# A GRU and an FHN oscillator in one loop: GRU products spread over four stages, linear terms and gate inputs laid in PSUM by ScalarE, 47 in place of 53 VectorE operations a step

## The chip, the cores and the metric

One Trainium2 chip, 8 cores. Each core runs the same program on its own 8 of the 64 batch rows; nothing is exchanged between cores. The metric is the device time in microseconds (us) of the slowest core. The kernel before takes 488.26 us (median of 3 runs, 487.9 to 490.2).

## The reference

The input `x` has 64 batch rows, 64 time steps and 512 features. Two recurrences run over time.

```python
# GRU over x, first state cond
r = sigmoid(x @ W_ir + b + h @ W_hr + b')
z = sigmoid(x @ W_iz + b + h @ W_hz + b')
n = tanh(x @ W_in + b + r * (h @ W_hn + b'))
h = (1 - z) * n + z * h;      x1 = x + h
# FHN oscillator driven by x1, one classical Runge-Kutta (RK4) step per time step
dq = q - q**3 / 3 - p + x1 + tanh(q) @ coupling.T + bias
dp = 0.08 * (q + 0.7 - 0.8 * p)
q, p = clip(rk4(q, p)), ...;  out = x1 + q
```

So a time step has three 512x512 products with `h` for the GRU, and four products with `tanh(q)`, one for each stage of RK4. Each stage needs the `q` of the stage before.

## The kernel before, in words

Features lie on the 128 partitions in KC = 4 groups; a core's state is a tile of 128 x (4 x 8). Every float32 product is made of float16 parts: weights and state are split in a high and a low part, the matmuls with low weights and those with high weights write neighbouring columns of one PSUM slot (the HI and LO columns overlap), and the two 8-column results are added afterwards. A product of 512x512 is 16 tiles of two matmuls (32 moving columns each), 32 matmuls.

The GRU runs one time step ahead of the oscillator, in the gaps of its chain. The engines are programmed by hand: each has its own list of instructions in program order and waits on semaphores. An instruction that waits holds all that follow it on its engine.

- **TensorE** (`step`, L316). A stage (`stage`, L268) is 16 matmuls with low weights, which need the high part of `tanh(q)` (`th_done`, in two halves), and then 16 with high weights, which also need the low part (`tl_done`, two halves). `cur_sum` tells when half 0 and half 1 of the sums are there. All are on L275. After stage 0 come the 32 matmuls of the reset gate (`reset_sums`), after stage 1 the update gate's (`update_sums`), after stage 2 none, after stage 3 the candidate's (`candidate_sums`), which start the GRU step after. Those are L249 and L251. The input products of the second half of `x` are 12 rows of 12 matmuls with 256 columns (`late_input_row`, L227); one goes between stages 2 and 3 of every other time step, from t = 3, 24 steps in all. The program is a loop of two time steps: 12 rounds with a row and 18 without. At its end `forget` takes three semaphores down.
- **VectorE** (L769 to L842), 53 operations a time step. In each stage: square and cubic of `q` (L683, L689), the low part of the tanh in two halves (`low_tanh`, L669: needs ScalarE's float32 tanh), `add_base` (adds the linear terms), and then for both halves `add_low` (reads the LO columns of PSUM) and `next_q` (reads the HI columns, gives the next `q`). All multiply-adds are on L589. Between them stand clip, the linear terms (`add_term`), `drive` and `first_sum`, and of the GRU: four operations for the reset gate and the state's side of the candidate in stage 1, two for the update gate in stage 2, `keep` between the two `next_q` of stage 2, `new_h` after them, `low_h` in stage 3.
- **ScalarE** (L454 to L488), 31 operations. In each stage `tanh(n)`: for each half one ACTIVATE to float16 (L409, what TensorE waits for) and one to float32 (L410, for `low_tanh`). Between them copies scaled by a constant (L367), three gates: `reset_gate` after stage 1's tanh, `candidate` and `update_gate` after stage 2's; the high part of `h` (L371); and every other step a row of gate inputs (L386).
- **GpSimd** (L557 to L584): sums of the terms for `p` and for the linear parts of stages 2 and 3 (L493), the two operations of the candidate's input (`reset_state`, `candidate_input`, L541), `state_less_candidate`, `residual` (x1), `output`. In each of the first four time steps it also splits a quarter of the second half of `x` in float16 parts (L521 to L525).

The order of the GRU's part on ScalarE, VectorE and GpSimd before:

```python
tanh(4*t + 1); next_p_term(t, 2, q[1]); lin_term(3, 1, q[0]); lin_term(3, 2, q[1])
reset_gate(t + 1)
tanh(4*t + 2); next_p_term(t, 3, q[2])
candidate(t + 1); update_gate(t + 1)
tanh(4*t + 3)
```

## Time and profile before

| what | value |
|---|---|
| time of the profiled execution | 488.29 us |
| its span, first to last instruction, slowest core (core 0) | 486.5 us |
| spans of the 8 cores | 483.7 to 486.5 us |
| mean granted TensorE clock of the cores | 0.942 to 0.953 of full speed |
| busy: TensorE, VectorE, ScalarE, GpSimd | 86%, 88%, 61%, 46% |
| VectorE instructions | 3429 |

All rows of the profile are from core 0. A row of the timeline has the start and the length of an instruction, its engine (PE is TensorE, DVE VectorE, ACT ScalarE, POOL GpSimd), its line, its operands and how many like it follow one another without another between them (x16). Instructions of one engine overlap: the next begins before the one before has ended, if it does not need its result. Idle time ahead of an instruction stands in brackets with what ended it.

### The profile page before, as it was taken

To read this page: it belongs to the slowest core of one execution; us is meant where nothing else is said; L and a number is where in the kernel's file an instruction comes from. 1 tells how busy PE (TensorE), PEld (TensorE's weight loads), DVE (VectorE), ACT (ScalarE), POOL (GpSimd) and SP (SyncE) were. 2 spreads that over 40 slices of the span, in tenths; PEclk is the share of its full clock that TensorE was granted. 3 is DMA by queue.
4 is the path that set the end of the run, shared out by engine and by line. 5 is a ranking of instruction groups with operands and counts; after the bars stand their busy time and mean duration, and the time that the engine had idled before them with its cause. 6 is when DMAs were issued, how large, how long until landed. Compare 5 with 4: busy or idle time off the path is not lost.

```text
span 486.5 us, 37245 instructions; the slowest of 8 cores (483.7 to 486.5 us)
## 1 busy us (share of the span) xinstructions
PE 418.4 (86%) x14624; PEld 403.1 (83%) x14624; DVE 430.5 (88%) x3429; ACT 294.8 (61%) x2039; POOL 221.7 (46%) x914
## 2 busy tenths in 40 slices
PE   0886969999999999999898988889888998888995
PEld 0666868889899988899888988889888898888884
DVE  2666977999999999999999999999999999999996
ACT  3765545666666666666656666666666666666663
POOL 0002763454445444544555545455444554445543
PEclk9988988999999999999999999998899888889997
DMA  6970000000000000000000000000000000000000
GB/s 144 333 218 3 5 3 2 1 12 1 1 1 1 12 1 1 1 13 1 5 3 1 12 1 1 1 13 1 1 2 0 12 1 1 1 12 1 1 1 14
DMA packets 5835, 10.21 MB, mean 21 GB/s; under 512 B 896, under 2 KB 1920, under 8 KB 5760
## 3 DMA queue, kind: packets, MB, share of 16 engines
q1 hardware_dynamic: 5760, 9.47, 6.8%
q14 instruction: 60, 0.49, 0.4%
q8 instruction: 15, 0.25, 0.2%
HBM read 8.42 MB, written 1.05 MB: 19 GB/s over the span
## 4 chain that ended last, share of the span: by engine, by line
PE 82%; DVE 8%; issue 4%; ACT 4%; DMA 2%; POOL 1%; SPq 0%; POOLq 0%; DVEq 0%
PE cur L275 43%; PE rn_b L251 10%; PE rn_b L249 10%; PE z_b L249 5%; PE z_b L251 5%; PE x_b L227 5%; ACT mov L409 3%; PE cur L227 3%; DVE part L589 2%; DVE q L589 2%; DMA xr<-in_x 2%; DVE wih_lo L589 1%; DVE lin L589 1%; DVE mov L669 0%; ACT gi L378 0%
## 5 line engine op out<-in xcount | busy, mean ns | idle before, releaser
L275 PE MATMUL cur<-mov,cpl_lo 128*128 128x32 f16 x4096 | 144.1, 178 | 44.2 <-ACT mov L409 40.8
L275 PEld LDWEIGHTS cur<-mov,cpl_lo 128*128 128x128 f16 x4096 | 122.9, 96 | 53.1 <-ACT mov L409 49.5
L275 PE MATMUL cur<-mov,cpl_hi 128*128 128x32 f16 x4096 | 146.6, 178 | 0.8 <-DVE mov L669 0.7
L275 PEld LDWEIGHTS cur<-mov,cpl_hi 128*128 128x128 f16 x4096 | 125.4, 96 | 1.4 <-DVE mov L669 1.2
L409 ACT ACTIVATE mov<-q 128x16 f16<-128x16 f32 x384 | 79.7, 207 | 65.5 <-DVE q L589 65.5
L249 PE MATMUL rn_b<-hmov,whh_lo 128*128 128x32 f16 x2048 | 119.0, 177 | 0.0
L251 PE MATMUL rn_b<-hmov,whh_hi 128*128 128x32 f16 x2048 | 119.0, 177 | 0.0
L249 PEld LDWEIGHTS rn_b<-hmov,whh_lo 128*128 128x128 f16 x2048 | 108.9, 97 | 0.0
L251 PEld LDWEIGHTS rn_b<-hmov,whh_hi 128*128 128x128 f16 x2048 | 108.8, 96 | 0.0
L589 DVE SCALAR_TENSOR_TENSOR part<-cur,base 128x16 f32<-128x16 f32 x512 | 86.2, 174 | 23.9 <-PE cur L275 22.9
L669 DVE TENSOR_TENSOR mov<-t,mov 128x16 f16<-128x16 f32 x512 | 90.4, 177 | 5.9
L493 POOL TENSOR_TENSOR zs<-zs,zterm 128x32 f32<-128x32 f32 x192 | 48.3, 252 | 77.7 <-ACT zterm L367 77.7
L410 ACT ACTIVATE t<-q 128x16 f32<-128x16 f32 x384 | 76.6, 200 | 0.0
L249 PE MATMUL z_b<-hmov,whh_lo 128*128 128x32 f16 x1024 | 59.8, 178 | 0.0
L251 PE MATMUL z_b<-hmov,whh_hi 128*128 128x32 f16 x1024 | 59.8, 178 | 0.0
L589 DVE SCALAR_TENSOR_TENSOR q<-cur,part 128x16 f32<-128x16 f32 x384 | 58.3, 167 | 0.0
L409 ACT ACTIVATE mov<-qraw 128x16 f16<-128x16 f32 x128 | 26.6, 208 | 51.6 <-DVE qraw L589 51.6
L249 PEld LDWEIGHTS z_b<-hmov,whh_lo 128*128 128x128 f16 x1024 | 54.7, 97 | 0.0
L251 PEld LDWEIGHTS z_b<-hmov,whh_hi 128*128 128x128 f16 x1024 | 54.6, 96 | 0.0
L493 POOL TENSOR_TENSOR lin<-lin,lin_term 128x32 f32<-128x32 f32 x192 | 48.0, 250 | 9.7 <-DVE hn L589 0.4
L589 DVE SCALAR_TENSOR_TENSOR v<-sq,q 128x32 f32<-128x32 f32 x256 | 51.2, 200 | 0.0
L683 DVE TENSOR_TENSOR sq<-q 128x32 f32<-128x32 f32 x256 | 51.0, 199 | 0.0
(78 smaller groups left out, 802.3 us busy)
## 6 DMA issues: line engine op xcount, KB each, us to landing
wih_raw<-in_w_ih SPq DMA_DIRECT2D x12, 256.0 KB, 8.8
whh_raw<-in_w_hh SPq DMA_DIRECT2D x12, 256.0 KB, 8.6
xr<-in_x SPq DMA_DIRECT2D x2, 512.0 KB, 11.0
cpl_raw<-in_coupling SPq DMA_DIRECT2D x4, 256.0 KB, 13.4
out<-y SPq DMA_DIRECT2D x8, 128.0 KB, 2.1
vecs<-in_vecs SPq DMA_DIRECT2D x1, 14.0 KB, 2.2
h<-in_cond SPq DMA_DIRECT2D x1, 16.0 KB, 7.7
```

What stands on the lines that cost most here:

```text
L227: last = nc.tensor.matmul(out_cols, wp, xp, start=start and k == e == 0, stop=False, skip_group_check=True)
L249: nc.tensor.matmul(slot[:, WITH_LOW_WEIGHTS], whh[1][:, k, m * P:(m + 1) * P], hmov[:, k, WITH_LOW_WEIGHTS], start=first and i == k == 0, ...
L251: last = nc.tensor.matmul(slot[:, WITH_HIGH_WEIGHTS], whh[0][:, k, m * P:(m + 1) * P], hmov[:, k, WITH_HIGH_WEIGHTS], start=False, stop=Fa ...
L275: return nc.tensor.matmul(slot[:, cols], wp[:, k, m * P:(m + 1) * P], t[:, k, cols], start=start, stop=False, skip_group_check=True)
L409: nc.scalar.activation(mov[n % 2][:, k0:k1, HI], src[:, k0:k1, :], ACT.Tanh).then_inc(th_done, 1)
L410: nc.scalar.activation(t32[:, k0:k1, :], src[:, k0:k1, :], ACT.Tanh).then_inc(t32_done, 1)
L493: return nc.gpsimd.tensor_tensor(flat(o), flat(a), flat(b), op)
L589: return nc.vector.scalar_tensor_tensor(out=o, in0=a, scalar=k, in1=b, op0=op0, op1=op1)
L669: nc.vector.tensor_tensor(mov[n % 2][:, k0:k1, LO], t32[:, k0:k1, :], mov[n % 2][:, k0:k1, HI], ALU.subtract).then_inc(tl_done, 1)
L683: nc.vector.tensor_tensor(flat(sq), flat(q[s]), flat(q[s]), ALU.mult).then_inc(sq_done, 1)
```

## The change

1. TensorE: the 48 tiles of the GRU are cut at 13, 27, 38 and 48. Tiles 0 to 12 go between stage 3 and stage 0 (all low-weight matmuls first, then all high ones), 14 after stage 0, 11 after stage 1, 10 after stage 2. The order is candidate, reset, update; `rn_sum` comes with tile 31, in the gap after stage 1, `z_sum` with the last.
2. ScalarE writes half of each linear term and of each gate input into the HI and the LO columns of the PSUM slots before the products start (`lay`), and the products are added to it: 3 operations for the linear terms of stages 1, 2 and 3, 3 for the gates. Two scaled copies and `high_h` leave ScalarE; it has 34 operations.
3. VectorE: `add_base` only in stage 0; the reset gate and the state's side of the candidate become one `tensor_reduce` over the LO and HI columns of 8 slots (128 elements), the update gate another (64 elements); `high_h` comes to it. 47 operations. Their order changes.
4. All GRU results are read later: the reset reduce and gate and the candidate in stage 2, the update gate, `keep`, `high_h`, `new_h` in stage 3.
5. The 12 input rows go between stage 3 and stage 0, from t = 7. The loops: 2 rounds of two steps, 12 rounds of two steps with a row, 8 rounds of four steps. `forget` takes seven semaphores down.

```diff
+            FILL_TO = (13, 27, 38, 48)
+            def first_fill(count):
+                pe.wait_ge(rn_pre, 2 * count)
+                pe.wait_ge(hhi_done, count)
+                for tile in GRU_TILES[:FILL_TO[0]]:
+                    low_tile(*tile)
+                pe.wait_ge(hlo_done, count)
+                for tile in GRU_TILES[:FILL_TO[0]]:
+                    high_tile(*tile)
...
+                if n % 4 > 0:
+                    pe.wait_ge(cur_pre, 3 * (n // 4) + n % 4)
...
-            def step(n, h_count, input_row_of=None):
-
-                stage(n)
-                reset_sums()
-                stage(n + 1)
-                update_sums()
-                stage(n + 2)
+            def step(i, input_row_of=None):
+
+                stage(4 * i)
+                fill(1, i + 1)
+                stage(4 * i + 1)
+                fill(2, i + 1)
+                stage(4 * i + 2)
+                fill(3, i + 1)
+                stage(4 * i + 3)
                 if input_row_of is not None:
                     late_input_row(input_row_of)
-                stage(n + 3)
-                candidate_sums(h_count)
-
+                first_fill(i + 2)
...
+            def lay_linear(t, s):
+                act.wait_ge(lin_done[s], (s + 1) * (t + 1))
+                lay(cur_pair[s % 2], 0, CUR_SLOT, lin[s][:, :, :], cur_pre)
...
                 tanh(4 * t)
-                if t == 0:
-                    high_h(1)
-                act.wait_ge(w1_done, t + 1)
-                scaled(w1x2, w1, TIMES[2]).then_inc(w1x2_done, 1)
+                if t > 0:
+                    act.wait_ge(z_done, t)
                 next_p_term(t, 0, z)
-                scaled(w1d3, w1, TIMES[3]).then_inc(w1d3_done, 1)
                 lin_term(2, 0, z)
                 lin_term(3, 0, z)
                 act.wait_ge(clip_done, t + 1)
                 lin_term(2, 1, q[0])
+                lay_linear(t, 1)
 
                 tanh(4 * t + 1)
                 next_p_term(t, 2, q[1])
                 lin_term(3, 1, q[0])
                 lin_term(3, 2, q[1])
+                lay_linear(t, 2)
+
+                tanh(4 * t + 2)
+                next_p_term(t, 3, q[2])
+                lay_linear(t, 3)
                 if more:
                     reset_gate(t + 1)
-
-                tanh(4 * t + 2)
-                next_p_term(t, 3, q[2])
+                    candidate(t + 1)
+
+                tanh(4 * t + 3)
+                next_p_term(t, 4, q[3])
                 if more:
-                    candidate(t + 1)
                     update_gate(t + 1)
-
-                tanh(4 * t + 3)
...
                 if t + 2 < T:
-                    high_h(t + 2)
...
+                    lay_reset_input(t + 2)
+                    lay_update_input(t + 2)
...
+
+                next_p(t, 2, 3)
                 if more:
                     reset_state(t + 1)
                     candidate_input(t + 1)
-
-                next_p(t, 2, 3)
-                if more:
-                    state_less_candidate(t + 1)
-
+                    state_less_candidate(t + 1)
+                next_p(t, 3, 4)
+                if more:
                     residual(t + 1)
```

VectorE's list of a time step after the change, in full:

```python
if t > 0:
    clip_q(t)
drive(t); low_tanh(n, 0); square(n); first_sum(t); low_tanh(n, 1); cubic(n)
add_term(t, 1, 0); add_base(t); add_term(t, 1, 1)
add_low(n, 0); next_q(n, 0); add_low(n, 1); next_q(n, 1)

square(n + 1); low_tanh(n + 1, 0); cubic(n + 1); low_tanh(n + 1, 1); add_term(t, 2, 2)
add_low(n + 1, 0); next_q(n + 1, 0); add_low(n + 1, 1); next_q(n + 1, 1)

square(n + 2); low_tanh(n + 2, 0); reset_and_state_sums(t + 1)
cubic(n + 2); low_tanh(n + 2, 1); add_term(t, 3, 3)
add_low(n + 2, 0); next_q(n + 2, 0); add_low(n + 2, 1); next_q(n + 2, 1)

square(n + 3); low_tanh(n + 3, 0); update_sums(t + 1)
cubic(n + 3); low_tanh(n + 3, 1); keep(t + 1); high_h(t + 1); new_h(t + 1)
add_low(n + 3, 0); low_h(); next_q(n + 3, 0); add_low(n + 3, 1); next_z(t + 1); next_q(n + 3, 1)
```

## Rows read from the trace of the kernel before

**Rows 1.** The page: busy time by engine, and its costliest group of matmuls.

```profile
PE 418.4 (86%) x14624; PEld 403.1 (83%) x14624; DVE 430.5 (88%) x3429; ACT 294.8 (61%) x2039; POOL 221.7 (46%) x914
...
L275 PE MATMUL cur<-mov,cpl_lo 128*128 128x32 f16 x4096 | 144.1, 178 | 44.2 <-ACT mov L409 40.8
```

**Rows 2.** Timeline of TensorE, 407 to 415 us: start, length, instruction.

```profile
407.85 0.56 PE L275 MATMUL cur<-mov,cpl_hi 128*128 128x32 f16 x16
...
409.44 0.60 PE L275 MATMUL cur<-mov,cpl_hi 128*128 128x32 f16 x16
...
411.09 0.58 PE L275 MATMUL cur<-mov,cpl_hi 128*128 128x32 f16 x16
...
412.72 0.55 PE L275 MATMUL cur<-mov,cpl_hi 128*128 128x32 f16 x16
...
414.33 0.55 PE L275 MATMUL cur<-mov,cpl_hi 128*128 128x32 f16 x16
```

**Rows 3.** Timeline of VectorE in the same step.

```profile
408.25 0.17 DVE L589 SCALAR_TENSOR_TENSOR part<-cur,base 128x16 f32<-128x16 f32 x1
...
408.45 0.17 DVE L589 SCALAR_TENSOR_TENSOR part<-cur,base 128x16 f32<-128x16 f32 x1
408.54 0.17 DVE L589 SCALAR_TENSOR_TENSOR q<-cur,part 128x16 f32<-128x16 f32 x1
...
408.72 0.17 DVE L589 SCALAR_TENSOR_TENSOR q<-cur,part 128x16 f32<-128x16 f32 x1
...
409.35 0.16 DVE L669 TENSOR_TENSOR mov<-t,mov 128x16 f16<-128x16 f32 x1
...
411.09 0.19 DVE L589 SCALAR_TENSOR_TENSOR v<-sq,q 128x32 f32<-128x32 f32 x1
411.32 0.20 DVE L589 SCALAR_TENSOR_TENSOR base<-v,w 128x32 f32<-128x32 f32 x1
```

**Rows 4.** Timeline of ScalarE in the same step.

```profile
408.74 0.21 ACT L409 ACTIVATE mov<-q 128x16 f16<-128x16 f32 x1 [0.29 <-DVE q L589]
...
408.97 0.20 ACT L409 ACTIVATE mov<-q 128x16 f16<-128x16 f32 x1
...
413.21 0.23 ACT L391 ACTIVATE r<-r 128x32 f32<-128x32 f32 x1 [0.33 <-DVE r L589]
...
414.16 0.22 ACT L395 ACTIVATE n_gate<-npre 128x32 f32<-128x32 f32 x1
```

**Rows 5.** Timeline of TensorE in the last step, which has no GRU products.

```profile
479.54 0.60 PE L275 MATMUL cur<-mov,cpl_hi 128*128 128x32 f16 x16
...
481.19 0.59 PE L275 MATMUL cur<-mov,cpl_hi 128*128 128x32 f16 x16
```

**Rows 6.** Groups by line: x count, busy us, mean ns, idle before.

```profile
L589 DVE SCALAR_TENSOR_TENSOR wih_lo<-wih_raw,wih_hi 128x512 f16<-128x512 f32 x12 | 7.7, 688 | 3.4 <-ACT wih_hi L364 3.3
...
L386 ACT ACTIVATE gi<-x_b,gi_bias 128x256 f32<-128x256 f32 x12 | 5.7, 474 | 7.7 <-PE x_b L227 7.7
```

**Rows 7.** Timeline of GpSimd in the same step.

```profile
413.54 0.25 POOL L493 TENSOR_TENSOR rhn<-r,hn 128x32 f32<-128x32 f32 x1
413.87 0.25 POOL L541 TENSOR_TENSOR npre<-rhn,gi 128x32 f32<-128x32 f32 x1
```

**Rows 8.** Timeline of TensorE where its loop goes round.

```profile
417.13 0.18 PE L251 MATMUL rn_b<-hmov,whh_hi 128*128 128x32 f16 x1
417.55 0.56 PE L275 MATMUL cur<-mov,cpl_lo 128*128 128x32 f16 x16 [0.24 <-ACT mov L409]
```

**Rows 9.** Timeline of TensorE around an input row, in the middle of the run.

```profile
184.56 0.27 PE L227 MATMUL x_b<-xhi,wih_hi 128*128 128x256 f16 x1
...
185.86 0.56 PE L275 MATMUL cur<-mov,cpl_lo 128*128 128x32 f16 x16
```

**Rows 10.** Timeline of TensorE around the first input row.

```profile
72.03 0.39 PE L227 MATMUL x_b<-xhi,wih_hi 128*128 128x256 f16 x1 [3.15 <-POOL xlo L525]
...
74.56 0.64 PE L275 MATMUL cur<-mov,cpl_lo 128*128 128x32 f16 x16
```

More of the change, by code:

```diff
@@ new lines, in _, with fill @@
+            RN_TILES = 2 * len(TILES)
+            def first_fill(count):
[6 more added lines that the diff above has]
+                    high_tile(*tile)
+            def fill(part, count):
+                for j in range(FILL_TO[part - 1], FILL_TO[part]):
+                    if j == RN_TILES:
+                        pe.wait_ge(z_pre, count)
+                    low_tile(*GRU_TILES[j])
+                    last = high_tile(*GRU_TILES[j])
+                    if j == RN_TILES - 1:
+                        last.then_inc(rn_sum, 1)
+                if FILL_TO[part] == len(GRU_TILES) and FILL_TO[part - 1] < FILL_TO[part]:
+                    last.then_inc(z_sum, 1)
@@ L283, in stage @@
                             for k in range(k0, k1):
[L284 removed]
+                                product(cpl[1], m, mh, k, WITH_LOW_WEIGHTS, start=n % 4 == 0 and m == m0 and k == 0)
                 for mh, (m0, m1) in enumerate(HALVES):
@@ L352, in _ @@
+            with pe.Fori(0, MG) as m:
+                step(0)
+                step(1, input_row_of=m)
+                forget(2)
+            with pe.Fori(0, (LOOP_TO - ROWS_TO) // 4):
+                step(0)
+                step(1)
+                step(2)
+                step(3)
+                forget(4)
             stage(0)
-            reset_sums()
+            fill(1, 1)
             stage(1)
-            update_sums()
+            fill(2, 1)
             stage(2)
+            fill(3, 1)
@@ L762, in _ @@
             keep(0)
+            high_h(0)
             new_h(0)
+            dve.wait_ge(h_done, 1)
+            low_h()
             low_coupling(3)
             dve.wait_ge(drive_bias_done, 1)
-            drive(0)
-            first_sum(0)
-            low_h(1)
             for t in range(T):
@@ L823, in _ @@
-                if more:
+                    high_h(t + 1)
                     new_h(t + 1)
-                square(n + 3)
-                low_tanh(n + 3, 0)
-                cubic(n + 3)
-                low_tanh(n + 3, 1)
+                add_low(n + 3, 0)
                 if t + 2 < T:
-                    low_h(t + 2)
-                add_base(t, 3)
-                if more:
-                    drive(t + 1)
-                add_low(n + 3, 0)
+                    dve.wait_ge(h_done, t + 2)
+                    low_h()
```

300 lines of the change are left out of this document (156 added, 144 removed).

## The prediction

> **What bounds the kernel now.** The page comes first: VectorE and TensorE are busy for 88% and 86% of the span, and TensorE's largest idle time, 44.2 us, ends with ScalarE's tanh [rows 1]. No engine is full, so a chain through several engines has to be looked for. I read one time step engine by engine. Call H the start of a stage's high-weight matmuls. H of stages 2, 3, 0, 1 and 2 are at 407.85, 409.44, 411.09, 412.72 and 414.33: intervals of 1.59, 1.65, 1.63 and 1.61 us, 6.48 a time step [rows 2]. TensorE issues a matmul every 0.025 us (16 low ones and 16 high ones are 0.80), so 1.60 is a stage and a filled gap of 32 matmuls. But the gap of 1.59 has no filling. There the chain sets the end, measured from H: VectorE's first part at 0.40, the second at 0.60, q of half 0 at 0.69, of half 1 at 0.87 [rows 3]; tanh of half 0 at 0.89, of half 1 at 1.12; the next H is 0.47 behind this last one [rows 2, 4]. In the last time step, without any GRU product, H to H is still 1.65 [rows 5]. **So chain and filling are equally long; shorter fillings alone give next to nothing.** What counts is what the change puts into the chain.
>
> **Rules of the working.** A VectorE operation that needs the one before starts 0.21 behind it (0.23 for v to base); an independent one 0.09 behind a half tile's [rows 3], about 0.105 behind a full one's. VectorE's step from 16 to 512 elements, 0.17 to 0.69 us, is 1.05 ns an element [rows 3, 6]: a reduce of 128 elements would last 0.29 and hold the queue 0.21; one of 64, 0.22 and 0.14. The low tanh of half 1 starts 0.09 before H today [rows 3] and is needed by TensorE's fifth high matmul, 0.10 behind H; with 0.23 from its start to TensorE, the latest harmless start is H - 0.13. What it is later, the sums are later.
>
> **Stage 1, the plain one.** New order part 0, q 0, part 1, q 1: 0.40, 0.61, 0.70, 0.91; tanh of half 1 at 1.11; next H at 1.58. The reorder gives half 0 0.08 and half 1, which decides, nothing. **1.58, was 1.61.**
>
> **Stage 0.** From q of half 1 (0.67 before H) VectorE has clip (-0.47), drive (-0.365), low tanh 0 (-0.26), square (-0.17), first_sum (-0.065), low tanh 1 (+0.04), cubic (0.13), lin1 (0.235), base (0.34), lin1 again (0.445), part 0 at 0.57 in place of 0.40. Low tanh 1 alone delays the sums by 0.17, the queue as much. The rest follows: q 1 at 1.08. **1.75, was 1.63.**
>
> **Stage 2** is where the step breaks. ScalarE's list is now tanh of stage 2, a zterm, lay 3, reset gate, candidate, and only then tanh of stage 3. Lay 3 needs lin3, which VectorE adds behind low tanh 0 (-0.365), the reduce (-0.275), cubic (-0.065) and low tanh 1 (0.04), at 0.13. So lay 3 starts at 0.35 and the reset gate at 0.50 (0.15 for a 64-element ACTIVATE, an estimate above the 0.12 at which two of 16 elements follow each other: 408.74 to 408.97 is two of them [rows 4]). From the reset gate to the candidate it is 0.95 today, through both GpSimd operations (starts at 413.21, 413.54, 413.87 and 414.16) [rows 4, 7], and none of the four changes in size: candidate at 1.45, tanh of stage 3 at 1.57 and 1.80, next H at 2.27. Without the wait tanh would start at 0.98. The waiting candidate stands ahead of the tanh that the whole oscillator waits for. **2.27, was 1.59.**
>
> **Stage 3.** Tanh of half 0 starts 0.70 before H, its float32 twin 0.12 later and is 0.20 long, so low tanh 0 stands at -0.35 (0.03 for the hand-over), z reduce -0.26, cubic -0.12, low tanh 1 -0.02. The reduce ends at -0.04, update gate 0.00 to 0.23, keep 0.26, high_h 0.47, new_h 0.57, and only then part 0, at 0.67 in place of the 0.40 that the sums would allow. low_h fits between part 0 and q 0. q 0 is at 0.88, part 1 0.97, q 1 1.18. The three lays of ScalarE (0.12 to 0.58) and the first filling (low tiles from 0.70, when high_h has landed, high ones to 1.35) end before TensorE can start stage 0 at 1.35. **1.85, was 1.65.**
>
> The fillings are 0.65, 0.70, 0.55 and 0.50 us; each gap is longer, so TensorE is hidden everywhere but below. **Sum of the step: 1.58 + 1.75 + 2.27 + 1.85 = 7.45, against 6.48: +0.97, 62 times (63 steps have a GRU part, ends differ): +60.1 us.**
>
> **Ends of loops.** Where TensorE's loop goes round, 0.40 us pass between two matmuls in place of 0.025 [rows 8], 30 times. After: 22 times, with four more semaphore updates, bounded by nothing and by another 0.40; I take 0.10, nearer the whole of three updates and a branch. 22 x 0.50 less 30 x 0.40: -1.0 us.
>
> **Rows.** A row takes 1.30 [rows 9]. Before it stood in an empty gap: 0.40 + 1.30 + 0.40 = 2.10 against 1.59, 0.51 x 12 = 6.1 us. Now it shares the gap with 26 matmuls and the loop's end: 0.40 + 1.30 + 0.65 + 0.50 + 0.40 = 3.25 against 2.25, 1.0 x 12 = 12.0. +5.9 us. ScalarE turns a row into gate inputs one step later, ahead of the lays. That is 0.47 long [rows 6], so it holds the queue about 0.12 + 0.26 = 0.38: the lays for the candidate end at 0.96 in place of 0.58, the 26 matmuls at 1.61 in place of 1.35, 0.26 x 12 = 3.1 us.
>
> **Start.** The first row waits 3.15 us for GpSimd's split, and then runs for 2.53 in place of 1.30 us, right behind TensorE's idle time [rows 9, 10]. From t = 7 the split is long done: -4.4 us.
>
> The remaining edits (scales, biases, memsets, first sums of step 0) run once at the start, beside weight loads: nothing. Two scaled copies and high_h less on ScalarE, six lays more: beside the chain except lay 3, which is counted. If a lay were dearer than 0.15, only lay 3 (once) would show.
>
> Sum: 60.1 - 1.0 + 5.9 + 3.1 - 4.4 = +63.7 on the profiled execution's span of 486.5, 550.2; 1.8 more lie around it (488.29 in all, the median is 488.26). **552 us.**
>
> **A rule beside it.** The Trainium skill, page VectorE: DVE Perf Modes, section on the TRN2 errata, gives an operation from PSUM 120 cycles plus its elements at 0.96 GHz: 0.26 and 0.19 us for the reduces, 0.03 less each; an estimate of 3 to 4 us less in all. I keep the price from the slope of the rows. Its list "Rules for kernel authors" warns of tensor_reduce on a hot path as the slowest operation, which no row before shows.
>
> **Rivals.**
> - *ScalarE's queue alone* (0.20). VectorE's insertions cost nothing: low tanh 1 at -0.15, lin3 at -0.05, lay 3 at 0.17, reset gate 0.32, candidate 1.27, tanh 1.39 and 1.62, H at 2.09. For it: nothing here shows a reduce, its hold could be 0.10. Against: keep, high_h and new_h stand before part 0. Step 3 x 1.58 + 2.09 = 6.83, +21.7 us; with the four smaller terms (+3.6), 514.
> - *Dearer reduces or slower rows* (0.10). A reduce that holds the queue twice as long adds 0.21 + 0.14 a step, 22 us: 574. TensorE would idle more, and behind idle time a row ran at half the rate [rows 10]: 12 rows at 2.53, +15 us: 567.
> - *Faster: the candidate comes in time* (0.04). Place: ScalarE's list between the tanh of stage 2 and that of stage 3. It decides from the point where candidate starts before H + 0.69, so the reset gate before H - 0.26; then all stages take 1.58, 6.32 a step, -9.9 us, with the smaller terms 482. Against it: lay 3, which waits for lin3, stands ahead of the gate.
> - *Faster: VectorE's number of operations decides* (0.01). Six fewer at 0.105 are 0.63 a step, 39 us: 453. Against: its 88% contain waits for its own results, and the chain was 1.65 with an emptier VectorE [rows 5]. The Trainium skill's same list on the VectorE page advises to minimize the number of operations, not their waits.
> - *The change does not do what it says* (0.02): fillings and order move nothing, since chain and filling were equal: 488.
>
> **How the numbers follow.** The forecast has 0.63, with 536 to 566 as its own range: reduces that hold the queue for no more than a full tile (0.105 in place of 0.21 and 0.14) save 0.14 a step, 9 us; loop ends between nothing and 0.40 for the four updates are -2 to +7; the rest is the rounding of some forty hand-overs. With the first rival and most of the second the range is 510 to 568; outside are the faster cases, the unchanged one, and the ends of both. Faster by over 0.5% (about what a measurement can tell from no change): 0.05. Within: 0.02. Slower: 0.93, all other cases.
>
> **What would show it.** In the changed profile ScalarE's candidate ends a long idle time on GpSimd's npre, and the tanh of stage 3 starts right behind it; H of stage 2 to H of stage 3 is about 2.27, and TensorE idles some 0.9 us there. VectorE's part of stage 3 starts 0.67 behind H, behind new_h; stage 0's 0.57. A time step without a row takes 7.45. A reduce lasts 0.29 and 0.22. Rows run behind stage 3 with H to H of 3.25. Wrong it would be if candidate finds its input ready, if r to n is much shorter than 0.95, or if steps take under 6.8.

## The result, and the profile after

The changed kernel takes **599.62 us** (median of 4 runs, 599.1 to 600.4) against 488.26: ratio 1.2272, interval 1.2238 to 1.2307. The forecast was 552, its range 510 to 568. The direction was right; the loss is 111 us where 64 were forecast.

The page of the changed kernel, slowest core: engines, two of the rows of slices, the queues that carry instructions, and the group that answers to [rows 1].

```profile
PE 466.2 (78%) x14624; PEld 436.3 (73%) x14624; DVE 419.8 (70%) x3051; ACT 348.0 (58%) x2228; POOL 223.8 (37%) x914
...
PE   0877888888888888888888585886868688686885
...
PEclk9977677688888899778897678676767778586786
...
q8 instruction: 85, 1.39, 1.0%
...
L310 PE MATMUL cur<-mov,cpl_lo 128*128 128x32 f16 x4096 | 148.4, 182 | 102.1 <-ACT mov L479 48.3
```

VectorE has 378 operations fewer, and its share falls from 88% to 70%, while TensorE's idle time ahead of the low products rises from 44.2 to 102.1 us. From the second half of the run on, many slices of TensorE drop to 5 or 6 tenths, one after a few at 8. The queue that loads instructions carries 85 packets, 1.39 MB; before it was 15, 0.25 MB. The cores' granted clock is 0.75 to 0.80 of the full one on average, 0.94 to 0.95 before.

One step of the changed kernel late in the run. TensorE first, from stage 3 of the step before to the next round of its loop:

```profile
500.49 0.61 PE L310 MATMUL cur<-mov,cpl_hi 128*128 128x32 f16 x16
...
502.33 0.73 PE L310 MATMUL cur<-mov,cpl_hi 128*128 128x32 f16 x16
...
504.27 0.59 PE L310 MATMUL cur<-mov,cpl_hi 128*128 128x32 f16 x16
...
505.95 0.69 PE L310 MATMUL cur<-mov,cpl_hi 128*128 128x32 f16 x16
...
507.86 0.55 PE L310 MATMUL cur<-mov,cpl_lo 128*128 128x32 f16 x16 [0.72 <-ACT mov L479]
508.26 0.61 PE L310 MATMUL cur<-mov,cpl_hi 128*128 128x32 f16 x16
...
513.96 0.61 PE L310 MATMUL cur<-mov,cpl_lo 128*128 128x32 f16 x16 [4.08 <-issue]
514.40 0.59 PE L310 MATMUL cur<-mov,cpl_hi 128*128 128x32 f16 x16
...
516.09 0.59 PE L310 MATMUL cur<-mov,cpl_hi 128*128 128x32 f16 x16
```

H to H is 1.84, 1.94, 1.68, 2.31, then, over the round, 6.14, and 1.69 us in the stage 0 behind it. ("issue" means that the engine waited for nothing that the profile shows.) ScalarE in the same step, stages 2 and 3:

```profile
506.32 0.23 ACT L453 ACTIVATE cur<-lin 128x64 f32<-128x64 f32 x1 [0.42 <-DVE lin L660]
506.48 0.21 ACT L439 ACTIVATE r<-rhn_sum 128x32 f32<-128x32 f32 x1
507.38 0.23 ACT L443 ACTIVATE n_gate<-npre 128x32 f32<-128x32 f32 x1 [0.69 <-POOL npre L612]
507.52 0.20 ACT L479 ACTIVATE mov<-q 128x16 f16<-128x16 f32 x1
```

This is the queue that was forecast: lay 3 waits for lin3, the reset gate stands behind it, the candidate waits 0.69 us for GpSimd, and the tanh that the oscillator needs starts right behind the candidate. VectorE there:

```profile
505.65 0.28 DVE L690 TENSOR_REDUCE rhn_sum<-rn_b 128x64 f32<-128x128 f32 x1
505.85 0.18 DVE L660 SCALAR_TENSOR_TENSOR v<-sq,q 128x32 f32<-128x32 f32 x1
...
507.95 0.22 DVE L694 TENSOR_REDUCE z<-z_b 128x32 f32<-128x64 f32 x1
...
508.80 0.18 DVE L708 TENSOR_TENSOR h<-zd,n_gate 128x32 f32<-128x32 f32 x1
508.90 0.17 DVE L660 SCALAR_TENSOR_TENSOR part<-cur,v 128x16 f32<-128x16 f32 x1
```

The reduces last 0.28 and 0.22 us (0.29 and 0.22 came from the slope), and the first part of stage 3 stands behind the new state, 0.64 us behind H (0.67 forecast). The Trainium skill's TRN2 errata (page VectorE: DVE Perf Modes) would give 0.26 and 0.19, 0.02 to 0.03 less than the trace; the trace decides. The Trainium skill's "Rules for kernel authors" on the same page call the reduce the slowest VectorE operation. Here its 0.28 us are no more than the slope gives for its number of elements; what it costs is its place in the queue, where the next operation starts 0.20 behind its start.

The first part of stage 0 inside a loop body (the first line) and right behind a round (the second):

```profile
502.96 0.17 DVE L660 SCALAR_TENSOR_TENSOR part<-cur,base 128x16 f32<-128x16 f32 x1
...
514.88 0.17 DVE L660 SCALAR_TENSOR_TENSOR part<-cur,base 128x16 f32<-128x16 f32 x1 [4.11 <-PE cur L310]
```

Inside the body it starts 0.63 behind H, behind VectorE's other operations of the stage. Behind a round H comes so late that those are long done, and it starts 0.48 behind H.

**Where the 111 us are.** All 255 distances from H to H, by the stage at which they start. The forecast column is worked out from the prediction's terms:

```
          sum before  sum after  difference  forecast
0 -> 1       105.7      114.7       +9.0       +7.4
1 -> 2       103.6      108.5       +4.9       -1.9
2 -> 3       112.2      147.4      +35.2      +31.7
3 -> 0       118.5      181.1      +62.6      +26.5
```

Three lines are within 7 us. The fourth holds 36 of the missing 48: it contains the ends of the loops and the rows. Inside a loop body the distance 3 to 0 is 1.84 to 1.92, and 1.91 to 1.93 in most steps behind a row (1.85 forecast). Where a loop goes round it is 2.95 for the two bodies of two steps (2.35 forecast), 3.8 to 3.9 for 9 of the 12 with a row (3.25), 5.2, 5.0 and 5.0 for the other three, and for the body of four steps 6.5, 6.5, 6.2, 6.1, 6.2, 6.1, 6.2, with 2.78 at its last end, from which nothing goes back (2.35).

### The profile page after: what moved, and what is told of

The parts are those of the page before. It is cut to its first block, busy times and chain, and to the rows that moved or that the text cites. A ratio compares the mean times of both kernels' runs of the same rounds, so it can differ in the third digit from the quotient of the medians.

```text
span 598.0 us, 37302 instructions; the slowest of 8 cores (594.0 to 598.0 us)
## 1 busy us (share of the span) xinstructions
PE 466.2 (78%) x14624; PEld 436.3 (73%) x14624; DVE 419.8 (70%) x3051; ACT 348.0 (58%) x2228; POOL 223.8 (37%) x914
## 3 DMA queue, kind: packets, MB, share of 16 engines
q8 instruction: 85, 1.39, 1.0%
## 4 chain that ended last, share of the span: by engine, by line
PE 36%; issue 19%; DVE 18%; POOL 8%; ACT 8%; PEld 7%; DMA 2%; PEldq 1%; POOLq 0%; SPq 0%; DVEq 0%; ACTq 0%
PE cur L310 20%; PE rn_b L257 7%; PE rn_b L263 6%; DVE q L660 4%; DVE part L660 3%; POOL rhn L607 3%; POOL npre L612 3%; POOL zs L563 3%; ACT n_gate L443 2%; DVE rhn_sum L690 2%; DVE mov L736 2%; PE cur L237 2%; PEld x_b L237 2%; DVE sq L660 2%; PEld cur L310 2%
## 5 line engine op out<-in xcount | busy, mean ns | idle before, releaser
L310 PE MATMUL cur<-mov,cpl_lo 128*128 128x32 f16 x4096 | 148.4, 182 | 102.1 <-ACT mov L479 48.3
L310 PE MATMUL cur<-mov,cpl_hi 128*128 128x32 f16 x4096 | 162.4, 182 | 0.3 <-DVE mov L736 0.2
L310 PEld LDWEIGHTS cur<-mov,cpl_hi 128*128 128x128 f16 x4096 | 135.7, 100 | 5.9 <-DVE mov L736 0.5
L257 PEld LDWEIGHTS rn_b<-hmov,whh_lo 128*128 128x128 f16 x2048 | 97.5, 101 | 12.8 <-issue 8.1
L263 PEld LDWEIGHTS rn_b<-hmov,whh_hi 128*128 128x128 f16 x2048 | 96.1, 100 | 0.0
L660 DVE SCALAR_TENSOR_TENSOR part<-cur,v 128x16 f32<-128x16 f32 x384 | 64.5, 168 | 42.0 <-PE cur L310 42.0
L453 ACT ACTIVATE cur<-lin 128x64 f32<-128x64 f32 x192 | 43.7, 228 | 56.0 <-DVE lin L660 55.6
L257 PE MATMUL z_b<-hmov,whh_lo 128*128 128x32 f16 x1024 | 68.7, 179 | 0.9 <-issue 0.7
L660 DVE SCALAR_TENSOR_TENSOR part<-cur,base 128x16 f32<-128x16 f32 x128 | 21.7, 169 | 57.9 <-PE cur L310 57.7
L563 POOL TENSOR_TENSOR lin<-w,lin_term 128x32 f32<-128x32 f32 x128 | 32.8, 257 | 61.3 <-ACT lin_term L419 60.2
L660 DVE SCALAR_TENSOR_TENSOR sq<-q 128x32 f32<-128x32 f32 x256 | 51.1, 199 | 6.6
```

The lines of the kernel that those rows point to most:

```text
L257: nc.tensor.matmul(slot[:, WITH_LOW_WEIGHTS], whh[1][:, k, m * P:(m + 1) * P], hmov[:, k, WITH_LOW_WEIGHTS], start=start, stop=False, skip ...
L263: return nc.tensor.matmul(slot[:, WITH_HIGH_WEIGHTS], whh[0][:, k, m * P:(m + 1) * P], hmov[:, k, WITH_HIGH_WEIGHTS], start=False, stop=Fa ...
L310: return nc.tensor.matmul(slot[:, cols], wp[:, k, m * P:(m + 1) * P], t[:, k, cols], start=start, stop=False, skip_group_check=True)
L453: nc.scalar.activation(o, source.unsqueeze(2).broadcast_to([P, KC, 2, B]), ACT.Copy, scale=0.5).then_inc(done, 1)
L563: return nc.gpsimd.tensor_tensor(flat(o), flat(a), flat(b), op)
L660: return nc.vector.scalar_tensor_tensor(out=o, in0=a, scalar=k, in1=b, op0=op0, op1=op1)
```

## Experiments

Ratios are to the kernel before, run on the same chip: 487.9 us beside e1 to e4, 491.9 beside e5 to e8, 488.1 to 488.5 beside the rest. "By ratio" means the ratio times 488.3.

### e1 and e2: the body of four steps

e1 is the changed kernel with

```diff
-            with pe.Fori(0, (LOOP_TO - ROWS_TO) // 4):
+            with pe.Fori(0, (LOOP_TO - ROWS_TO) // 2):
                 step(0)
                 step(1)
-                step(2)
-                step(3)
-                forget(4)
+                forget(2)
```

and e2 the kernel before with its last loop four steps long instead of two:

```diff
-            with pe.Fori(0, (LOOP_TO - GI_LOOP_TO) // UNROLL):
+            with pe.Fori(0, (LOOP_TO - GI_LOOP_TO) // 4):
                 step(0, 1)
                 step(4, 2)
-                forget(2, 8)
+                step(8, 3)
+                step(12, 4)
+                forget(4, 16)
```

> The changed kernel, its last TensorE loop with a body of 2 time steps (16 rounds) in place of 4 (8 rounds). Theory A (a body of 4 steps is dear to repeat, whatever else stands at the loop's end): in the changed kernel's trace a round of it takes 6.1 to 6.5 us from stage 3 to stage 0, against 1.85 to 1.92 inside a body, and a round of a two-step body 2.95. So 7 rounds at +4.4 and one at +0.9 (31.7 us) become 16 at +1.05 (16.8): 585 us, 15 us faster. Rival B (each round costs the same, by the seven semaphore updates): 8 more rounds at 4.4, 635 us.

> The kernel before with nothing changed but its second TensorE loop: 9 rounds of 4 time steps in place of 18 of 2. Theory A (the length of the body makes the round dear): 8 rounds at +4.4 in place of 17 at +0.4, about +28 us: 516 us, with idle time of TensorE of about 4 us at each round. Rival B (a round costs by the semaphore updates, three here): 9 rounds fewer at 0.43, 484 us.

e1: 582.69, ratio 1.1927 (1.188 to 1.1975), 17 us faster, with twice as many rounds. e2: 531.24, ratio 1.0875 (1.0831 to 1.0919), 43 us slower with half as many. Instruction packets: e1 19 (0.31 MB), e2 91 (1.49 MB), of 16 KB each. In e1 none comes between 315 and 564 us; in the changed kernel and in e2 nine or so come in each round of the four-step loop, all through it. One round of e1 and one of e2 on TensorE's timeline:

```profile
463.04 0.61 PE L310 MATMUL cur<-mov,cpl_hi 128*128 128x32 f16 x16
...
465.52 0.61 PE L310 MATMUL cur<-mov,cpl_lo 128*128 128x32 f16 x16 [0.87 <-PEq L373]
```

```profile
455.86 0.61 PE L275 MATMUL cur<-mov,cpl_lo 128*128 128x32 f16 x16 [3.34 <-issue]
...
459.34 0.21 PE L249 MATMUL rn_b<-hmov,whh_lo 128*128 128x32 f16 x1 [1.87 <-issue]
```

In e2 TensorE stands idle for 3.34 us with nothing to wait for, and once more for 1.87 in the next stage. Over its eight rounds these waits are 3.3 to 3.9 and 1.3 to 1.9 us, 42 in all, nearly the whole of e2's loss. In the changed kernel there is one a round, 4.1 to 4.5 us; in e1 none is left. Body length alone does it, in either kernel, and the packets go with it. From this I read that the code of a body of two steps (2 x 224 matmuls and as many weight loads) stays loaded and that of four steps is loaded again in each round. Which limit is passed was not tried.

### e6, and later e17: what a semaphore update costs

e6 is the kernel before with four updates of an otherwise unused semaphore at each round's end:

```diff
                 pe.sem_inc(hlo_done, -h_count)
+                for _ in range(2):
+                    pe.sem_inc(spare, 2)
+                    pe.sem_inc(spare, -2)
```

> The kernel before with seven in place of three semaphore updates at each round of TensorE's loops (a spare semaphore goes up and down twice). A round of a two-step body costs 0.43 us in the kernel before and 1.03 in the changed one. Theory (each update costs TensorE's queue about 0.15): 30 rounds at +0.6, +18 us, 506 us. Rival (the updates are cheap, the round costs more in the changed kernel because its waits, or what it fetches, differ): less than +3 us.

513.10, ratio 1.0437 (1.0418 to 1.0455), 21 us over the kernel before, and the round is 2.70 in place of 2.07 us. The first matmul of a round, of e6:

```profile
440.17 0.61 PE L276 MATMUL cur<-mov,cpl_lo 128*128 128x32 f16 x16 [0.84 <-PEq L344]
```

Before it was 0.24, ended by ScalarE's tanh [rows 8]. 0.63 / 4 = 0.16 us for one update; 30 rounds make 19 us. The theory's 18 holds, the rival does not. The changed kernel has seven updates for three: its two-step rounds are 1.03 longer than a step inside a body, 0.42 before, 0.61 more and nearly the same. My term was 0.10.

### e3 and e7: the candidate and the reset reduce moved back

e3 puts the candidate behind the tanh of stage 3; e7 also puts the reset reduce behind the low tanh and lin3:

```diff
                     reset_gate(t + 1)
-                    candidate(t + 1)
 
                 tanh(4 * t + 3)
+                if more:
+                    candidate(t + 1)
...
-                if more:
-                    reset_and_state_sums(t + 1)
                 cubic(n + 2)
                 low_tanh(n + 2, 1)
                 add_term(t, 3, 3)
+                if more:
+                    reset_and_state_sums(t + 1)
```

> The changed kernel with ScalarE's candidate behind the tanh of stage 3 in place of ahead of it. Theory (the candidate, which waits for GpSimd, holds up that tanh): H of stage 2 to H of stage 3 falls from 2.32 to about 1.75 us, 0.55 x 62, 34 us faster: 566 us. keep in stage 3 needs the candidate through GpSimd (state_less_candidate), which I expect in time or 0.1 late. Rival (VectorE's order sets stage 2, the reduce above all): less than 5 us.

> The changed kernel with the candidate behind the tanh of stage 3 (as in the run with that edit alone, 575.3 us) and the reset reduce of stage 2 behind the low tanh of half 1 and the last term of lin3, in place of ahead of cubic. Theory (the reduce holds up the low tanh, and that the sums): stage 2 to 3 falls from 1.80 to about 1.62 us, lay 3 starts 0.2 earlier; -0.15 x 62 = -9: 566 us. Rival (the low tanh was not late): same as 575.

e3: 575.31, ratio 1.1775 (1.1728 to 1.1821), 24 us faster; 2 to 3 falls from 2.32 to 1.80, and 3 to 0 rises from 1.92 to 2.04, because the later candidate makes the new state late. VectorE in e3:

```profile
507.10 0.19 DVE L700 TENSOR_TENSOR zd<-zg,hmn 128x32 f32<-128x32 f32 x1 [0.28 <-POOL hmn L564]
```

e7: 570.09, ratio 1.160 (1.1577 to 1.1623), by ratio 566.4; 2 to 3 is 1.66. Both forecast mechanisms of stage 2 hold; the candidate is worth 0.52 us (0.59 forecast), the reduce's place 0.14.

### e4: rows ahead of stage 3

```diff
+                if input_row_of is not None:
+                    late_input_row(input_row_of)
                 stage(4 * i + 3)
-                if input_row_of is not None:
-                    late_input_row(input_row_of)
                 first_fill(i + 2)
```

> The changed kernel with the 12 input rows between stages 2 and 3 again, in place of between stage 3 and the first filling. Theory (in the changed place the row shares one gap with 26 matmuls and the loop's round and cannot hide): stage 3 to 0 falls from 3.91 to 2.95 in 12 rounds, -11.5 us; stage 2 to 3 rises from 2.32 to 0.40 + 0.50 + 1.30 + 0.40 = 2.60, +3.4 us; sum -8: 592 us. Rival (the row is hidden in either place by other waits): same, 600 us.

588.05, ratio 1.2036 (1.1987 to 1.2084), 11.6 us faster for 12 rows, more than the 8 expected. A row now ends in 2 to 3, at 2.76, where the stage was idle anyway, and the round falls to 2.75. In the changed kernel three rows also ran at half rate, at the lower of TensorE's two clock levels (1.2 in place of 2.4 GHz); one of them, of the changed kernel:

```profile
106.97 0.37 PE L237 MATMUL x_b<-xhi,wih_hi 128*128 128x256 f16 x1
107.13 0.42 PE L237 MATMUL x_b<-xlo,wih_hi 128*128 128x256 f16 x1
107.35 0.42 PE L237 MATMUL x_b<-xhi,wih_lo 128*128 128x256 f16 x1
...
111.28 0.55 PE L310 MATMUL cur<-mov,cpl_lo 128*128 128x32 f16 x16 [0.93 <-PEq L373]
```

Its matmuls follow each other at 0.21 us; such a row costs 1.1 to 1.3 us more than the others' 3.9. In e4 none of the 12 runs so, which is 3.4 of its 11.6 us.

### e5: the old cut of the state products

`FILL_TO = (16, 32, 48, 48)` in place of `(13, 27, 38, 48)` in the changed kernel.

> The changed kernel with the GRU tiles cut at 16, 32 and 48 again (32 matmuls after stages 3, 0 and 1, none after stage 2) in place of 13, 27, 38, 48. Theory (the gaps are set by the chain, the spread of products decides nothing): the three filled gaps need 1.60 us and have 1.92, 1.75 and 1.68, so within 3 us of the changed kernel's 599.6; the rounds of the loops, where the filling lies ahead of the stall, 0.15 longer, +3. Rival (the spread of the products is what was gained): some 0.1 us in each of 3 gaps, +15 to +20 us.

612.25, ratio 1.245 (1.2429 to 1.2472), by ratio 608: 8 us slower, not within 3. Inside a body 3 to 0 goes from 1.84 to 1.92 up to 1.96 to 2.15. The first group cannot start before the new state has come, so its six further matmuls, 0.15 us, stand on the path; I had taken that gap for covered. But the trace has a second cause: eight of e5's rows run at half rate, for three of the changed kernel's, which is some 5 us. Against both, the other three stages are 3 us shorter together. So the spread itself saves up to 8 us in the changed kernel; its own part is not separated from the clock's.

### e8, e10, e13: the gates back at their old places

e8 is the changed kernel with the reduces, ScalarE's gates and GpSimd's operations back in the stages of the kernel before, drive back in stage 3, the old cut, rows ahead of stage 3 and bodies of two steps; the laying of linear terms and gate inputs stays, and so does first_sum in stage 0. ScalarE's part of the edit:

```diff
                 lay_linear(t, 2)
+                if more:
+                    reset_gate(t + 1)
...
                 next_p_term(t, 3, q[2])
+                if more:
+                    candidate(t + 1)
                 lay_linear(t, 3)
                 if more:
-                    reset_gate(t + 1)
-                    candidate(t + 1)
+                    update_gate(t + 1)
```

e10 adds the order of waits of e9 below and has four updates for seven (one semaphore counts all layings); with it, the first group of products waits for the low state at once. e13 undoes that last point, for a fifth update:

```diff
                 pe.wait_ge(laid, 6 * count - 4)
-                pe.wait_ge(hlo_done, count)
+                pe.wait_ge(hhi_done, count)
                 for tile in GRU_TILES[:FILL_TO[0]]:
                     low_tile(*tile)
+                pe.wait_ge(hlo_done, count)
```

> The changed kernel with what is laid in PSUM and the two reduces kept, but the gates at their old places: tiles cut at 16, 32, 48; reset reduce and gate in stage 1, candidate and update gate in stage 2, keep and high_h ahead of stage 3's low tanh, drive and the next z in stage 3; rows ahead of stage 3; loops of two steps. Theory (the loss is in the places and in the loops' rounds, not in laying and reducing): stages of 1.62, 1.61, 1.60 and 1.65 as before, 6.5 a step; rounds at 1.03 in place of 0.43 give +18, the missing wait for the first row -5: 500 us. Rival (laying and reduces cost the chain themselves): steps of 7 us and more, above 530.

> The kernel that has products spread over four stages and the layings, but the gates at their places of before (532 us), with ScalarE's layings counted by one semaphore in place of three and the wait for the high state left to the one for the low state: TensorE updates 4 semaphores at a round's end in place of 7. Waits swapped as in the run with swapped waits. Theory: an update costs 0.17 us, so 30 rounds give back 3 x 0.17 x 30 = 15 us, and the swapped waits 256 x 0.04 to 0.06 = 10 to 15 us: 504 (range 500 to 511). Rival: only one of the two holds, 517 to 522. If the spread products were the cost, the run would stay above 525.

> The run with gates back and four updates (516), with one thing undone: TensorE's first group of state products waits for the high state alone, and for the low state only ahead of its second half, as before; that costs a fifth update per round. In the trace of the run with four updates the group starts at 302.71, when the low state is there, where TensorE was free from 302.3 on, and the distance from the last group of stage 3 to that of stage 0 is 2.03 inside a step pair against 1.67 before. Theory: that wait of 0.36 to 0.42 us, 63 times, is what is left of this kernel's distance to the kernel before, besides updates: 516 - 63 x 0.38 + 30 x 0.17 = 497 (range 494 to 501). Rival: stage 0 would be as late for another reason (the layings, more waits on TensorE), and the kernel stays above 510.

e8: 532.24, ratio 1.0819 (1.0799 to 1.0838), well above the 500 that I expected. e10: 515.92, ratio 1.0562 (1.0533 to 1.0591), above again. e13: 498.68, ratio 1.0218 (1.0203 to 1.0232), as expected. TensorE at the end of a step, of e10 and of e13:

```profile
301.88 0.57 PE L309 MATMUL cur<-mov,cpl_hi 128*128 128x32 f16 x16
302.71 0.55 PE L257 MATMUL rn_b<-hmov,whh_lo 128*128 128x32 f16 x16 [0.26 <-DVE hmov L671]
...
303.91 0.55 PE L309 MATMUL cur<-mov,cpl_hi 128*128 128x32 f16 x16
```

```profile
301.36 0.57 PE L310 MATMUL cur<-mov,cpl_hi 128*128 128x32 f16 x16
301.77 0.55 PE L257 MATMUL rn_b<-hmov,whh_lo 128*128 128x32 f16 x16
...
303.30 0.56 PE L310 MATMUL cur<-mov,cpl_lo 128*128 128x32 f16 x16 [0.58 <-PEq L371]
```

In e10 the group starts 0.83 behind H, in e13 0.41; without that one wait, and with an update more, the kernel is 17 us faster. From e8 to e13 the distances out of stages 0 to 2 fall by 15 us in all, from 1.71 each to 1.61, 1.61 and 1.58, and those of 3 to 0 by 17, of which two updates fewer are 10.

**Six fewer VectorE operations a step then bring nothing.** e13 has them, with the layings, and is 10.6 us slower by ratio. Its distances 3 to 0 sum to 129.0 in place of 118.5, most of it two further updates (30 x 0.32 = 9.6); stage 0 adds 3.7, and the row that no longer waits takes 4.2 away. Stages 1 and 2 take what they took before, 1.61 and 1.58. Stage 0 does not: in the loop without rows it is 1.61 behind a round, but 1.75 inside the body, at the full clock, with the first part at 0.56 (1.63 and 0.48 before). In stage 0 e13 keeps the change's order of VectorE operations, drive apart; that this makes the 0.12 is read from the rows, not tested. Without it and the two updates e13 would stand at 485, an estimate from these sums, beside e11's 484. H, base, first part and the next H of such a stage 0 of e13:

```profile
310.12 0.57 PE L310 MATMUL cur<-mov,cpl_hi 128*128 128x32 f16 x16
...
311.87 0.57 PE L310 MATMUL cur<-mov,cpl_hi 128*128 128x32 f16 x16
```

```profile
310.34 0.23 DVE L658 SCALAR_TENSOR_TENSOR base<-w,v 128x32 f32<-128x32 f32 x1
...
310.68 0.17 DVE L658 SCALAR_TENSOR_TENSOR part<-cur,base 128x16 f32<-128x16 f32 x1
```

### e15: the spread without the late gates

e13 with `FILL_TO = (13, 27, 38, 48)`.

> The run with gates back and five updates, with the change's cut of the state products (13, 27, 38, 48 of 48 by stage) instead of 16, 32, 48, 48. Theory: with the gates at their old places the first group is covered (it ends before stage 0's operands are there), so the spread itself moves nothing but the update gate's products, which now end in stage 3: within 3 us of that run, or up to 10 slower if the update gate comes late. Rival: the spread is worth 3 tile pairs x 0.05 us x 63 = 9.5 us here too, as it was in the changed kernel with and without it (612 against 600), so 488.

591.78, ratio 1.214 (1.2121 to 1.2159): 93 us slower than e13, where I had expected at most 10. VectorE in e15:

```profile
404.22 0.19 DVE L658 SCALAR_TENSOR_TENSOR lin<-q,lin 128x32 f32<-128x32 f32 x1
405.18 0.29 DVE L688 TENSOR_REDUCE rhn_sum<-rn_b 128x64 f32<-128x128 f32 x1 [0.77 <-PE rn_b L263]
405.38 0.17 DVE L658 SCALAR_TENSOR_TENSOR part<-cur,v 128x16 f32<-128x16 f32 x1
...
407.74 0.23 DVE L692 TENSOR_REDUCE z<-z_b 128x32 f32<-128x64 f32 x1 [1.03 <-PE z_b L263]
407.88 0.17 DVE L658 SCALAR_TENSOR_TENSOR part<-cur,v 128x16 f32<-128x16 f32 x1
```

The spread ends the reset gate's products one stage later, and those of the update gate too. The reduces wait 0.77 and 1.03 us, and the oscillator's part, ready long since, stands behind them: 1 to 2 is 2.28 and 2 to 3 2.50. So the spread cannot be had with the reduces at their old places: what reads the products has to move with them. Whether later reduces with early gates would do was not tried.

### e9, e12, e14: the order of two waits

VectorE's first part waits for TensorE's sum and for an operand of its own. The kernel before names the sum first in stages 1 to 3 and last in stage 0; the changed kernel names it last throughout. e9 is the changed kernel with the sum first, e12 the kernel before with it last, e14 the kernel before with it first in stage 0 too (on top of e11). e9's edit:

```diff
+                dve.wait_ge(cur_sum, 2 * n + hf + 1)
                 if hf == 0 and n % 4 == 0:
                     dve.wait_ge(base_done, n // 4 + 1)
                 elif hf == 0:
                     dve.wait_ge(v_done, n + 1)
-                dve.wait_ge(cur_sum, 2 * n + hf + 1)
```

> The changed kernel, where VectorE's first part of each stage waits for TensorE's sum first and for v or the base second, as stages 1 to 3 of the kernel before do (the changed kernel has them the other way round). Theory: in the traces so far the first part begins 0.39 to 0.41 us after the start of the last group of products where the sum is waited for first (stages 1 to 3 before) and 0.46 to 0.48 us where it is waited for last (stage 0 before, every stage after, also with VectorE idle). So a late semaphore that is the last of an instruction's waits costs 0.06 to 0.08 us more, and this kernel saves 0.06 us in each of 256 stages, 15 us: 585 (range 580 to 590). Rival: the two distances differ by what VectorE did before, not by the order; then 600, within 2 us of the changed kernel, and the distance stays at 0.47.

> The kernel before, where VectorE's first part waits for the base first and for TensorE's sum last in every stage (before, stages 1 to 3 have the sum first). Theory of the order of waits: + 0.06 us in 192 stages, 488 + 12 = 500 (range 497 to 503), and the distance from the last group of products to the first part is 0.46 to 0.47 in all stages. Rival: the order does not matter, 488.

> The kernel before with rows from step 7 and with stage 0's waits in the order of the other stages (the sum first, the base second). Theory of the order of waits: 0.07 us less in 64 stages on top of the rows: 484.0 - 4.5 = 479.5 (range 478 to 482), and the distance from the last group of products to the first part in stage 0 falls from 0.46 to 0.48 to 0.40. Rival: in stage 0 the late tanh or another thing holds the next stage and 484 stays.

e9: 593.17, ratio 1.2148 (1.2117 to 1.218), 6 us faster, less than half of what I expected. e12: 494.62, ratio 1.0127 (1.0101 to 1.0153), 6 us slower, half. H and first part of a stage 1, of e12:

```profile
338.41 0.55 PE L275 MATMUL cur<-mov,cpl_hi 128*128 128x32 f16 x16
```

```profile
338.87 0.17 DVE L589 SCALAR_TENSOR_TENSOR part<-cur,base 128x16 f32<-128x16 f32 x1
```

That is 0.46 us, against 0.40 [rows 2, 3]. The distance is real in both directions, 0.39 to 0.41 in stages 1 and 2 with the late semaphore first and 0.46 to 0.48 with it last, but it counts only where the sum decides. In e12 stage 2, whose gap has no filling, takes the whole of it (1.58 to 1.65); stage 1, with 32 matmuls in its gap, goes from 1.61 to 1.62. In e9 it is stage 1 (1.68 to 1.61, 5 of the 6 us); in stages 0, 2 and 3 the part starts 0.53 to 0.64 behind H, held by VectorE's own queue. From e8 to e13 the granted clock is higher too (0.93 to 0.96 for 0.78 to 0.84), so that the order's part there is not separated.

e14: 485.10, ratio 0.9945 (0.9929 to 0.9961), no gain over e11. Its stages 0 are of two kinds. Behind a round the part does come earlier, 0.39 for 0.46 behind H, and the distance stays 1.61: the 64 matmuls of stage and filling fill it. Inside a body the base is the last to come (from 299.06 to 299.26 in e14's trace, the part at 299.36, 0.54 behind H); naming it last makes 1.63 to 1.65.

### e16: do the pieces add up

The changed kernel with the edits of e1, e4, e7 and e9 together. e7's edit puts the candidate behind the tanh of stage 3, later than the change has it; the other gates stay where the change has them.

> The changed kernel with its gates where the change has them, and everything else that cost put right: loop bodies of two steps, rows before stage 3, candidate behind the tanh of stage 3, reset sums behind the low tanh, the sum waited for first. Theory: the savings measured one at a time add up: 599.6 - 16.9 - 11.6 - 29.5 - 6.4 = 535 (range 528 to 542). What is then left over the kernel with gates back and five updates (about 497), some 38 us, is the price of the late gates and two more updates. Rival: the savings overlap (the loop's rounds and the rows share the half clock), and it stays at 545 or more.

535.09, ratio 1.0963 (1.0947 to 1.0978): 64.5 us less than the changed kernel, beside the sum of the four medians' savings (16.9 + 11.6 + 29.5 + 6.4 = 64.4). So close a fit is in part luck: e7's chip was slower, and by ratio the four sum to 67 and e16 saves 64. Over e13, e16 keeps 36 us, 10 of them two updates; some 26 us are the price of the late gates with what e16 has beside them (the spread, the late candidate). In its trace they lie in 3 to 0, 2.03 inside a body for 1.62, and in stage 0 and the rows.

### e11 and e17: versions faster than both

e11 is the kernel before with rows from step 7, through an extra plain loop of two rounds. e17 adds one update fewer: VectorE counts the low state on the low tanh's semaphore, nine a step in place of eight and one.

```diff
+            with pe.Fori(0, (ROWS_FROM - LOOP_FROM) // UNROLL):
+                step(0, 1)
+                step(4, 2)
+                forget(2, 8)
             with pe.Fori(0, MG) as m:
...
-                pe.sem_inc(hlo_done, -h_count)
                 pe.sem_inc(th_done, -2 * stages)
-                pe.sem_inc(tl_done, -2 * stages)
+                pe.sem_inc(tl_done, -9 * stages // 4)
```

> The kernel before with one part of the change alone: late input rows from step 7 instead of 3, through an extra plain loop of two rounds; nothing else differs. Theory: the first row's wait of 3.15 us for GpSimd's low half of x (rows 10) goes, and a row more or less in the first microseconds costs nothing else: 488.3 - 3.2 to - 4.5, so 484 to 485. Rival: the extra loop costs as much as it saves (its code is new to TensorE, 1 to 4 us at its first round), 487 to 489.

> The kernel before with rows from step 7 (484.0) and with one semaphore fewer for TensorE to reset at a round's end: VectorE counts the low state on the semaphore of its low tanh halves, so a round has two updates in place of three. Theory: four spare updates cost 21 us and two updates fewer (of seven) 12 to 15, so one costs 0.17 us in each of 30 rounds, 5 us: 479 (range 477 to 481), and the distance over a round falls from 2.07 to 1.9. Rival: three updates hide in the wait for the tanh of 0.24 us that stands behind them and only those beyond cost: then 484 stays, or 482.

e11: **484.00**, ratio 0.9909 (0.9887 to 0.993); the long distance of 6.71 at the first row is gone. e17: **478.47**, ratio 0.9789 (0.9763 to 0.9816), 10 us faster than the kernel before and the fastest of all. A round of e17, where [rows 8] had 0.24 us of waiting:

```profile
407.59 0.61 PE L275 MATMUL cur<-mov,cpl_hi 128*128 128x32 f16 x16
409.09 0.57 PE L275 MATMUL cur<-mov,cpl_lo 128*128 128x32 f16 x16
409.51 0.55 PE L275 MATMUL cur<-mov,cpl_hi 128*128 128x32 f16 x16
```

The round is 1.92 us, 0.15 less than 2.07. A two-step round is longer than a step inside the body by 0.26, 0.42, 0.57, 0.73 and 1.04 us for two, three, four, five and seven updates (e17, the kernel before, e10, e13, e6): each costs about the same.

## Why the prediction was wrong in size

- **What bounds the kernel, chain and filling equally long: held.** e13 has fewer VectorE operations at the same fillings and gains nothing; e12 and e14 show a part 0.07 later or earlier that moves a filled gap by 0.02 or not at all. Lighter fillings by themselves were not tested: in e15 the reduces wait for them.
- **Stage 2, 2.27: held.** 2.32 measured, by the mechanism named; e3 and e7 took it apart. The sum over the run, +35, stands beside +32.
- **Stage 0, 1.75: the mechanism held inside loop bodies,** where the part starts 0.53 to 0.62 behind H (0.57 forecast) and the distance is mostly 1.74 to 1.95. Behind a loop's end VectorE has the time to catch up, and the distance is 1.65 to 1.69. The working charged all 62 steps alike. That the sums agree, +9 beside +7, is in part luck: the first two odd steps (2.45 and 2.41 us) and the longer ones of the four-step bodies make up for it.
- **Stage 1, 1.58: missed by 0.10 us** (1.68), 7 us in all. The order part 0, q 0, part 1 was right, but with the sum waited for last part 0 starts at 0.47, not 0.40. I had read the 0.40 from stages with the other order; stage 0 of the kernel before had 0.46 to 0.48 in the same trace. The 0.21 us from an operation to one that needs it, credited to rows 3, stands in none of those rows; the changed kernel has it (514.88 to 515.09 us).
- **Stage 3, 1.85: held** (1.84 to 1.89 in most steps without a row ahead, part at 0.64 for 0.67).
- **Ends of loops, -1.0 us: this is the step that failed.** I took 22 rounds at 0.50. Four more updates are 0.63 and not 0.10, even above the bound of 0.40 that I had given (22 rounds: 12 us). The body of four steps was not priced at all; seven rounds of it stand at 6.1 to 6.5 where 2.95 is what a two-step round takes, some 23 us; e1, which trades it for more rounds, gives back 17. Together that is 35 of the 48 missing us. The doubled body looked like fewer ends, a gain.
- **Rows, +5.9 and +3.1.** A round with a row is 0.95 longer than one without, where the working has 0.90: that size held. (It sets 3.25, with 0.50 for the loop's end, against 2.25, with 0.40, and so counts 1.2 us twice.) Three rows at half rate, 3.4 us, come on top; I had that only as a rival. The +3.1 did not come: the step behind a row takes 0.05 us more, 0.6 in all. In e13, whose new state is not late, it takes 0.23 more (1.85 for 1.62).
- **Start, -4.4: held**; e11 measures it alone, 4.2 us.
- **The clock** stood in no term. With a stage 0 behind a round, the lower level makes 1.69 of 1.65, and 1.71 of 1.61 in the kernel before. With the three rows it is some 5 to 6 us, an estimate from these rows. The granted clock is 0.75 to 0.80 in the changed kernel, which idles more, and 0.93 to 0.96 in e13, where that idle time is gone; what else lowers it was not separated.

A step without a loop's end takes 7.5 to 7.8 us, 7.45 forecast.

Of the rivals, the one that named the dearer side (574, 567) had slow rows right, three of twelve, and reduces wrong. None had the loops.

Still open: how long a body may be before its code is loaded again, as a body of three steps was not tried; and how the lower clock divides over the terms.

## What to carry to other kernels

Price the control at a loop's end like any other work: count the semaphore updates that the engine on the path makes there, and look at the instruction queue's packets when a body grows. An engine's queue is in order, so before an operation that waits for another engine is put ahead of the operation on the chain, compare when both are ready; and where products are spread later, their consumers have to move too. Fewer operations on a busy engine brought nothing here, because the chain through it kept its length. And split a stage's distances by where they stand in the loop before taking a median: behind a round the same stage is another one.

## What the runs showed of the hardware

- TensorE, idle for 3.3 to 4.5 us with nothing to wait for, in each round of a body of 4 x 224 matmuls (in e2 again for 1.3 to 1.9); never with 2 x 224. Instruction packets 85 and 91 for 15 and 19, some nine of 16 KB in each such round.
- A semaphore update by TensorE at a loop's end: 0.15 to 0.16 us each, from two to seven of them.
- The same two waits cost VectorE 0.39 to 0.41 or 0.46 to 0.48 us from H to the first part, by their order: less where the late one is named first (e9, e12).
- A reduce of 128 or 64 elements from PSUM: 0.28 and 0.22 us, in line with VectorE's slope by elements.
- A matmul of 256 columns follows the one before at 0.11 us at the full granted clock and at 0.21 at half of it.
